# Third attention of a four-layer kernel: stacked score products and probabilities as the stationary side

### What does this kernel compute?

```python
# third cross attention: x (8*256 x 128), context (8*256 x 96)
HEADS = 8
DIM_HEAD = 128
ATTN_MATRIX_SCALE = 1.5
SCALE = DIM_HEAD ** (-0.5)
qh = _split_heads(jnp.einsum('bnq,qi->bni', x, Wq))
kh = _split_heads(jnp.einsum('bmc,ci->bmi', context, Wk))
vh = _split_heads(jnp.einsum('bmc,ci->bmi', context, Wv))
sim = jnp.einsum('hid,hjd->hij', qh, kh) * SCALE
mean = jnp.mean(sim, axis=-1, keepdims=True)
sim = (sim - mean) * ATTN_MATRIX_SCALE + mean
attn = jax.nn.softmax(sim, axis=-1)
out = jnp.einsum('hij,hjd->hid', attn, vh)
...
return jnp.einsum('bni,iq->bnq', out, Wout) + bout
```

### What does the change do?

Only layer 2 calls the new function; its block loop is unrolled. The three score products become one sum of 289 rows in three parts: K1 with S1 (128 rows: high keys with high queries, and 32 rows of low queries), K2 with S2 (128 rows), K3 with S3 (33 rows, the maximum row among them). S and K are put together by DMA. K3 and S3 are held twice, at partitions 0 and 64, and the two key tiles of a unit take one each, into two banks. In the weighted sum the 128x128 probabilities are the stationary side, and the context (high and low parts side by side, 226 columns; or the high part, 97) is the moving side, so the sum comes out with queries on the partitions. It is copied out by ScalarE and VectorE, added up on GpSimd, turned by four f32 transposes, and projected. GpSimd takes half of each low-part subtraction. Maxima run two blocks ahead and share one bank after the first two blocks.

```diff
                 attention_small_heads(nc, M)
                 gathered_projection(nc, M)
+            elif n == 2:
+                attention_wide(nc, M, n)
             else:
                 attention(nc, M, n)
...
     M.ct_lo = sb("ctxT_lo", [DC, NTOK], F16)
-    M.cv_hi = sb("ctx_hi", [P, NT, P], F16)
-    M.cv_lo = sb("ctx_lo", [P, NT, P], F16)
+    M.cv = sb("ctx_hi_lo", [P, NT, 232], F16)
+    M.cv_hi, M.cv_lo = M.cv[:, :, 0:P], M.cv[:, :, DA + 1:DA + 1 + P]
     M.A_hi = [n and sb(f"A{n}_hi", [P, L.H, DC], F16) for n, L in enumerate(LAYERS)]
     M.A_lo = [n and sb(f"A{n}_lo", [P, L.H, DC], F16) for n, L in enumerate(LAYERS)]
...
+def attention_wide(nc, M, layer):
+    L = LAYERS[layer]
+    NB = L.H * NQ
+    UQ = NT // 2
+    NU = NB * UQ
+    JOB, MAXB, UB = 6, 7, 4
+    VW = DA + 1
+    MAXS = NT
+    ps, A_hi, A_lo, C = M.ps, M.A_hi[layer], M.A_lo[layer], M.C[layer]
...
+        K1, K2, K3 = (sb(f"keys{i}", [P, NTOK], F16) for i in range(3))
+        S1, S2, S3 = (sb(f"queries{i}", [P, 4, QB], F16) for i in range(3))
+        QL = sb("q_lo", [DC, 2, QB], F16)
+        p = sb("p", [P, 2, 2 * QB], F32)
+        p_hi = sb("p_hi", [P, 3, 2 * QB], F16)
+        p_lo = sb("p_lo", [P, 3, 2 * QB], F16)
+        mpart = sb("max_part", [P, 2, MAXS], F32)
+        nmax = sb("neg_max", [P, 2, TQ], F16)
...
+                def stack(b):
+                    c = b % 4
+                    sp.wait_ge(qhi_done, b + 1)
+                    sp.dma_start(S2[64:P, c, :], S1[0:64, c, :]).then_inc(stacked[c], 16)
+                    sp.dma_start(S3[0:32, c, :], S1[64:DC, c, :]).then_inc(stacked[c], 16)
+                    sp.wait_ge(q_done, b + 1)
+                    sp.dma_start(S1[DC:P, c, :], QL[0:32, b % 2, :]).then_inc(stacked[c], 16)
+                    sp.dma_start(S2[0:64, c, :], QL[32:DC, b % 2, :]).then_inc(stacked[c], 16)
...
+            @block.tensor
+            def _(pe):
...
+                def max_scores(b, k):
+                    t, kb = divmod(k, NQ)
+                    if k == 0:
+                        pe.wait_ge(qhi_done, b + 1)
+                    step = MAXS * b + k
+                    bank = MAXB
+                    if b < 2:
+                        bank = (UB + 1, MAXB)[k % 2]
+                        if step >= 2:
+                            pe.wait_ge(m_done, step - 1)
+                    else:
+                        pe.wait_ge(m_done, step)
+                    nc.tensor.matmul(ps[:, bank, :], S1[0:DC, b % 4, t * P:(t + 1) * P],
+                                     M.ct_hi[0:DC, kb * QB:(kb + 1) * QB], start=True, stop=True
+                                     ).then_inc(m_ready, 1)
...
+                def scores(n):
+                    b, u = divmod(n, UQ)
+                    c = b % 4
+                    if n == 0:
+                        pe.wait_ge(keys_loaded, 6 * 16)
+                        pe.wait_ge(ones_set, 2)
+                    if u == 0:
+                        pe.wait_ge(stacked[c], 64 * (b // 4 + 1))
+                        pe.wait_ge(doubled[c], 16 * (b // 4 + 1))
+                    if n >= 2:
+                        pe.wait_ge(hi_done, n - 1)
+                    for i in range(2):
+                        o, ks = ps[:, 2 * (n % 2) + i, :], slice((2 * u + i) * P, (2 * u + i + 1) * P)
+                        nc.tensor.matmul(o, K1[:, ks], S1[:, c, :], start=True, stop=False)
+                        nc.tensor.matmul(o, K2[:, ks], S2[:, c, :], start=False, stop=False)
+                    for i in range(2):
+                        o, ks = ps[:, 2 * (n % 2) + i, :], slice((2 * u + i) * P, (2 * u + i + 1) * P)
+                        rows = slice(64 * i, 64 * i + 33)
+                        ins = nc.tensor.matmul(o, K3[rows, ks], S3[rows, c, :], start=False, stop=True)
+                    ins.then_inc(st_ready, 1)
+                def weighted(n):
+                    b, u = divmod(n, UQ)
+                    pe.wait_ge(lo_a, n + 1)
+                    pe.wait_ge(lo_b, n + 1)
+                    if u == 0 and b == 0:
+                        pe.wait_ge(m_done, 2 * MAXS)
+                    if u == 0 and b > 0:
+                        pe.wait_ge(ue_a, b)
+                        pe.wait_ge(ue_b, b)
+                    for i in range(2):
+                        kt = 2 * u + i
+                        for t in range(TQ):
+                            bank, at = UB + t // 2, (t % 2) * 2 * VW
+                            cols = slice(i * QB + t * P, i * QB + (t + 1) * P)
+                            nc.tensor.matmul(ps[:, bank, at:at + 2 * VW - 2], p_hi[:, n % 3, cols],
+                                             M.cv[:, kt, 0:2 * VW - 2], start=kt == 0 and t % 2 == 0, stop=False,
+                                             skip_group_check=True)
+                            ins = nc.tensor.matmul(ps[:, bank, at:at + DA], p_lo[:, n % 3, cols],
+                                                   M.cv[:, kt, 0:DA], start=False, stop=kt == NT - 1,
+                                                   skip_group_check=True)
+                    ins.then_inc(av_done, 1)
+                def turn(b):
+                    pe.wait_ge(us_done, b + 1)
+                    pe.wait_ge(r_done, min(b + 3, NB))
+                    if b >= 1:
+                        pe.wait_ge(o_done, 2 * b)
+                    for t in range(TQ):
+                        ins = nc.tensor.transpose(ps[0:DC, JOB, t * P:(t + 1) * P], us[:, b % 2, t, :], M.ident[:])
+                    ins.then_inc(t_ready, 1)
+                def project(b):
+                    h = b // NQ
+                    pe.wait_ge(t_done, b + 1)
+                    pe.wait_ge(q_done, min(b + 5, NB))
+                    for t in range(TQ):
+                        ins = nc.tensor.matmul(ps[:, JOB, t * D:(t + 1) * D], UT[:, b % 2, t * P:(t + 1) * P],
+                                               C[0:DC, h + 1, 0:D], start=True, stop=True)
+                    ins.then_inc(o_ready, 1)
+                for b in range(2):
+                    for k in range(MAXS):
+                        max_scores(b, k)
+                    if b == 0:
+                        max_row(0)
+                scores(0)
+                scores(1)
+                for b in range(NB):
+                    for u in range(UQ):
+                        n = UQ * b + u
+                        if is_block(b + 2):
+                            max_scores(b + 2, 2 * u)
+                        if is_unit(n + 2):
+                            scores(n + 2)
+                        if is_block(b + 2):
+                            max_scores(b + 2, 2 * u + 1)
+                        weighted(n)
+                        if u == 1 and is_block(b + 1):
+                            max_row(b + 1)
+                        if u == 2 and is_block(b - 1):
+                            turn(b - 1)
+                        if u == 3 and is_block(b + 3):
+                            query(b + 3)
+                        if u == 5 and is_block(b - 1):
+                            project(b - 1)
+                turn(NB - 1)
+                project(NB - 1)
+            @block.scalar
+            def _(act):
...
+                def exps(n):
+                    act.wait_ge(st_ready, n + 1)
+                    if n >= 2:
+                        act.wait_ge(lo_a, n - 1)
+                        act.wait_ge(lo_b, n - 1)
+                    if n >= 3:
+                        act.wait_ge(av_done, n - 2)
+                    s = ps[:, 2 * (n % 2):2 * (n % 2) + 2, :]
+                    nc.scalar.activation(p[:, n % 2, :].rearrange("p (b q) -> p b q", b=2), s, ACT.Exp,
+                                         scale=1.0 / QS).then_inc(p_done, 1)
+                    nc.scalar.activation(p_hi[:, n % 3, :].rearrange("p (b q) -> p b q", b=2), s, ACT.Exp,
+                                         scale=1.0 / QS).then_inc(hi_done, 1)
+                def u_first(b):
+                    act.wait_ge(av_done, UQ * (b + 1))
+                    if b >= 2:
+                        act.wait_ge(us_done, b - 1)
+                        act.wait_ge(rden_done, b - 1)
+                    nc.scalar.activation(UE[:, b % 2, 0:2, 0:2 * VW - 2],
+                                         ps[:, UB, 0:4 * VW].rearrange("p (t w) -> p t w", t=2)[:, :, 0:2 * VW - 2],
+                                         ACT.Copy).then_inc(ue_a, 1)
+                def turned(b):
+                    act.wait_ge(t_ready, b + 1)
+                    if b >= 2:
+                        act.wait_ge(o_ready, b - 1)
+                    nc.scalar.activation(UT[:, b % 2, :], ps[0:DC, JOB, :], ACT.Copy).then_inc(t_done, 1)
...
+                for b in range(NB):
+                    for u in range(UQ):
+                        n = UQ * b + u
+                        if is_unit(n + 2):
+                            exps(n + 2)
+                        if u == 1 and is_block(b + 1):
```

(84 more changed lines are left out.)

120 lines of the change are left out of this document (added).

### Where does the old version spend its time?

One profiled execution on the slowest core, in us unless ns is written; L12 is line 12 of the kernel. 1 busy time (PEld: TensorE's weight loads), 2 busy tenths in 40 slices (PEclk: granted clock), 3 DMA queues, 4 the chain that ended last, 5 costly groups with the idle time before them and its releaser, 6 DMA issues. The chain is left out here.

```text
span 2744.6 us, 47864 instructions
## 1 busy us (share of the span) xinstructions
PE 2376.1 (87%) x16584; PEld 1443.5 (53%) x16585; DVE 2006.3 (73%) x3978; ACT 1505.0 (55%) x2022; POOL 170.8 (6%) x162
## 2 busy tenths in 40 slices
PE   3698359999789986999999999999769969999777
PEld 3343148888556651444444444444346638888644
DVE  2675648888668876787778788885447758888778
ACT  1266227777455541566566666666548836777511
POOL 2100010000022211000000000000012210000000
PEclk9689569999899995999999999999979979999889
DMA  5001000000010000000000000000010000000000
GB/s 137 0 7 12 15 1 1 0 0 0 1 59 23 11 1 0 1 1 1 1 1 1 1 1 1 1 1 1 0 32 24 8 1 1 0 0 0 1 17 25
DMA packets 58145, 26.70 MB, mean 10 GB/s; under 512 B 38443, under 2 KB 54003, under 8 KB 57654
## 3 DMA queue, kind: packets, MB, share of 16 engines
q1 hardware_dynamic: 53396, 22.15, 3.3%
q10 hardware_dynamic: 4610, 2.71, 0.4%
HBM read 22.75 MB, written 2.10 MB: 9 GB/s over the span
## 5 line engine op out<-in xcount | busy, mean ns | idle before, releaser
L1009 ACT ACTIVATE at_p<-ps 128x1024 f32<-128x1024 f32 x384 | 393.3, 1024 | 435.5 <-PE ps L915 435.4
L1097 DVE TENSOR_TENSOR at_p_lo<-at_p,at_p_hi 128x1024 f16<-128x1024 f32 x384 | 468.6, 1220 | 146.1 <-ACT at_p_hi L1011 145.8
L1011 ACT ACTIVATE at_p_hi<-ps 128x1024 f16<-128x1024 f32 x384 | 390.6, 1017 | 0.0
L1064 DVE TENSOR_REDUCE at_max_part<-ps 128x1 f32<-128x512 f32 x512 | 341.3, 687 | 49.1 <-PE ps L889 44.6
L925 PE MATMUL ps<-at_p_hi,ctx_hi 128*128 128x256 f16 (+1 forms) x1024 | 336.1, 328 | 12.4 <-DVE at_p_lo L1097 9.5
L913 PE MATMUL ps<-at_q_hi,ctxT_hi 97*128 97x256 f16 (+1 forms) x1024 | 337.1, 329 | 0.0
L914 PE MATMUL ps<-at_q_hi,ctxT_lo 96*128 96x256 f16 (+1 forms) x1024 | 336.4, 329 | 0.0
L915 PE MATMUL ps<-at_q_lo,ctxT_hi 96*128 96x256 f16 (+1 forms) x1024 | 333.9, 326 | 0.0
L927 PE MATMUL ps<-at_p_lo,ctx_hi 128*128 128x256 f16 (+1 forms) x1024 | 332.9, 325 | 0.0
L926 PE MATMUL ps<-at_p_hi,ctx_lo 128*128 128x256 f16 (+1 forms) x1024 | 332.6, 325 | 0.0
L1700 DVE TENSOR_TENSOR ex_hidden_lo<-ex_hidden,ex_hidden_hi 128x512 f16<-128x512 f32 x256 | 195.4, 766 | 64.1 <-ACT ex_hidden L1657 63.8
(11 more groups left out here) (252 smaller groups left out, 4015.1 us busy)
## 6 DMA issues: line engine op xcount, KB each, us to landing
ex_w_raw<-in_L_w SPq DMA_DIRECT2D x8, 512.0 KB, 3.2
ex_w<-in_L_w SPq DMA_DIRECT2D x16, 256.0 KB, 2.8
ex_w_raw<-in_L_w SPq DMA_DIRECT2D x8, 256.0 KB, 2.6
raw<-in_L_q SPq DMA_DIRECT2D x3, 512.0 KB, 10.4
raw<-in_L_o SPq DMA_DIRECT2D x3, 512.0 KB, 12.3
raw<-in_L_k SPq DMA_DIRECT2D x3, 384.0 KB, 7.6
raw<-in_L_v SPq DMA_DIRECT2D x3, 384.0 KB, 9.5
ex_w_raw<-in_L_w SPq DMA_DIRECT2D x9, 128.0 KB
```

The source lines that it names most:

```text
L1009: nc.scalar.activation(p[par][:].rearrange("p (b q) -> p b q", b=2), s, ACT.Exp, scale=1.0 / QS).then_inc(exp_done, 1)
L1011: nc.scalar.activation(p_hi[par][:].rearrange("p (b q) -> p b q", b=2), s, ACT.Exp, scale=1.0 / QS).then_inc(exp_done, 1)
L1064: nc.vector.tensor_reduce(mpart[:, k:k + 1], ps[:, BANKS[b], :], AX.X, ALU.max).then_inc(job_free[b], 1)
L1097: nc.vector.tensor_tensor(p_lo[par][:], p[par][:], p_hi[par][:], ALU.subtract).then_inc(plo_done, 1)
```

### How long did it take before?

| what | value |
|---|---|
| measured, median of 3 | 2751.98 us |
| the profiled execution's own time | 2746.5 us |
| its span | 2744.6 us |
| TensorE matmul busy | 2376.1 us (87%) |
| VectorE busy | 2006.3 us (73%) |
| ScalarE busy | 1505.0 us (55%) |
| GpSimd busy | 170.8 us (6%) |
| mean granted TensorE clock | 0.922 |
| L1064 maximum, 128x512, 1300 to 2100 us | mean 687 ns |
| L1011 f16 exponential, 128x1024, 1300 to 2100 us | mean 1017 ns |
| L1547 GpSimd subtraction 128x512 (expert weights) | mean 1155 ns |
| L1057 VectorE query subtraction 96x512, 1300 to 2100 us | mean 685 ns |

### What was expected?

TensorE was taken to bound the third attention: units 833 us, start 28 and some 8, end 8, together 877 us, 54 less than before. So the kernel was predicted at 2700 us, range 2655 to 2750.

### What happened to the run time?

Faster: a run takes 3.1% less time than it did.

The kernel after takes 2666.09 us, the median of 4 runs (2664.91 to 2667.32), the kernel before 2752.25 us beside it. The ratio is 0.9687, 95% interval 0.967 to 0.9704: 86 us faster. The span of the profiled execution is 2662.8 us; before it was 2744.6. Ratios leave out slow executions: one of four of the kernel with the context stationary again took 3561.51 us at a granted clock of 0.64, and one of seven of the kernel before, run beside it, 2991.15 at 0.799.

The account below looks back on a forecast made before the run.

Parts of the forecast that it names:

- the waits for VectorE: Third attention: VectorE waits in order for queries and projections at two places of a block, adding 0.08 us a unit.
- the two spans that were compared: Third attention's length: 931 us before (about 1042 to 1973 us) against a forecast 877 us after, 54 less.
- The weighted pair: Weighted sum on TensorE: eight pairs of 226 and 97 columns at 0.15 us each, second limited by weight load, 1.20 us.
- Stacked scores: Scores on TensorE: the K3 pair costs 0.22 us and about 0.2 for going in and out, hardly less than two in a row.
- VectorE's share: VectorE per unit: two maxima, half of the 1.22 us subtraction and its jobs, about 2.4 us, so not the bound.
- the strongest way to a slower kernel: VectorE, slowed beside GpSimd, delays the maxima bank: unit 3.6 us, stage 960, kernel 2781; slower by over 0.2% had chance 0.13.
- The start: Ahead of the third attention's units: only 32 maxima at half clock, 28 us, with some 8 for queries; before, 64, about 56 us.
- The steady part: Third attention's units: 240 at 3.28 us and 16 without maxima at 2.85, 833 us.

### Why was the prediction right on the side and the range, and what it had wrong?

The prediction was 2700 us, 2655 to 2750; measured were 2666.09 us. The side and the mechanism in the large (TensorE bounds the third attention, its unit gets shorter, and so does the start) were right; the gain was 86 us where 52 were forecast. Mis-sized were the weighted sum (too dear) and the waits for VectorE (too cheap), and the two spans that were compared began and ended at unlike places.

**The main cause.** The third attention takes 868.3 us instead of 956.3, 88.0 us less. Of that, 28.0 us come from the start: two blocks of maxima ahead of the first unit instead of four, at half clock. With 32 maxima put back there, the kernel took 2690.75 us and the stage 24.8 us more, 22.9 of them ahead of the units; the other 5.1 of the 28.0 weren't tested. The rest is the unit, 3.21 us instead of 3.44, and 56.4 us of it come from two parts that work together: the weighted sum with the probabilities as the stationary side, which takes TensorE 1.01 us a unit instead of 1.30, and the subtraction shared with GpSimd, which lets VectorE give the bank of maxima back in time. With both undone the stage was 924.7 us; with only the turned sum in place 911.6; with only the shared subtraction 910.3; with both 868.3. Neither is worth more than 15 us alone. The reason shows where TensorE takes the next maximum directly behind a weighted sum, from 1200 to 1800 us: with the short, turned sum and VectorE subtracting alone it starts 0.57 us after the last weighted matmul, with the subtraction shared 0.19; with the longer sum 0.30 and 0.22. The 3.6 us that are left (88.0 − 28.0 − 56.4) are the net of the other changes, the unrolled loop, the stacked scores and the single bank of maxima among them.

**The weighted pair was mis-sized.** The prediction put a pair of matmuls of the weighted sum at 0.15 us, with 226 and 97 columns and the second held up by its weight load. The high part has 194 columns, and pairs began 0.127 us apart: 1.01 us a unit, not 1.20. No run shows a weight load that holds such a matmul up: the next one began 0.043 us after the 97-column one, and at 2.4 GHz the 291 columns of a pair alone take 0.121 us. "TensorE: Matmul & The Clock Gate" of the Trainium skill, in the section on the back-to-back issue gap, gives N/2.4 + 2.5 ns at full clock for N columns, as the gap of a matmul by itself; an estimate by that page is 83.3 + 42.9 = 126 ns for the pair, and the trace agrees. The same section warns that this under-counts at few columns; the trace doesn't bear that out here.

**Stacked scores: right.** The prediction said that the last part of the scores, two matmuls of 33 rows on different row groups that run at once, costs hardly less than two matmuls in a row, 0.42 us. The pair ran at once, with about 0.1 us on either side, 0.41 us in all. With three separate products instead, the kernel took 2673.81 us and the stage 7.9 us more; with the third part on all 128 rows 2673.04 us. The Trainium skill's page "TensorEngine Tiling (Array Packing)", under key properties, says that changing the tiling mode drains TensorE; the two gaps of 0.1 us agree, and they are gone from the trace with all 128 rows.

**VectorE's share: not the bound, but its waits were put too low.** The prediction counted half of the 1.22 us subtraction, so 2.4 us of VectorE a unit, and took VectorE as one that doesn't bound, with 0.08 us of waits. Its half took 1.04 us, not 0.61, beside GpSimd, and about 0.19 us of each unit's 3.21 was TensorE waiting. VectorE was 80% busy in the steady part, and still its order set waits: with VectorE doing the whole subtraction the kernel took 2708.42 us, and a unit got 0.17 us longer, at 82% busy. That is the mechanism that the prediction had named as the strongest way to a slower kernel, at work in a milder form; the shared subtraction holds it down. Waits of TensorE's weight loads for the maxima went from 38.6 us in 230 units to 82.9 in 218, but they aren't the price by themselves: behind the longer sum they rise from 46.0 to 78.2 us when the sharing is undone, and the stage only by 14.4.

**The start: right.** Forecast were 36 us from the first query matmul to the first exponential, 28 for the maxima and 8 for queries; it took 34.4 (1047.53 to 1081.9 us). For before it had 56 us for 64 maxima; first to last they took 56.8 (1043.3 to 1100.0 us). That 56 doesn't follow from the 18 matmuls in 20 us that it names, which would be 71: the window that it read begins before the first maximum.

**The steady part.** Forecast were 833 us; the units took 812 from the first exponential to the last weighted matmul (1081.9 to about 1894). The first 240 units came 3.20 us apart instead of 3.28, which is the 0.19 us of the weighted pairs less 0.11 of waits. The 16 at the end, most of them without maxima, took 43 us instead of 46.

**Unlike spans.** The prediction set 877 us for after against 931 for before. The 877 began at the first query matmul and had 8 us behind the last unit; the 931 began at the first maximum and ended at the last score matmul. From the first query matmul to the last weighted one the kernel before took 935 us (1041.0 to about 1976), and the prediction's own figures without those 8 give 869, so 66 us less and not 54. These 12 us, the 21 of the steady part and 2 of the start make up, within 1 us, the difference to the 88 of the stage.

### What carries over to other kernels?

Where one side of a product is narrow (97 or 194 columns here) and the other wide, make the wide one stationary in pieces of 128: TensorE pays for moving columns, 8 × 291 instead of 6 × 512 a unit, as long as weight loads stay hidden. A shorter unit on the bounding engine only pays if the engine that frees its buffers can follow: test the two parts alone and together, since here the turned sum alone gave 13 us, the shared subtraction alone 14, and both gave 56. The maxima ahead of the first unit were paid in full (22.9 us for 32), so start with the fewest blocks that the pipeline needs.

### What did the runs show of the hardware?

At full clock matmuls of 194 and 97 columns in turn, each with new 128x128 weights, started 0.127 us a pair; the loads, 97 ns each in the records, did not add to it.

Going from a matmul over 128 rows to a pair over 33 rows at partitions 0 and 64, which ran at once, took TensorE 0.31 us from start to start, and from the pair to the next over 96 rows 0.32, where 512-column matmuls else start 0.22 us apart. These two times 0.1 us ate nearly all of the overlap.

A VectorE subtraction of 512 columns took 0.68 us with GpSimd idle and up to 1.56 us beside it. In the unit around 1564 us of the kernel after, GpSimd's subtraction ended at 1564.55 us and VectorE's, begun at 1564.20, at 1565.09, 0.54 us after it. It was so in 183 of the 256 units: VectorE began while GpSimd was at work and ended 0.54 to 0.55 us after it, whether it had begun 0.34 us before GpSimd's end or 1.0. In 14 units VectorE began first, by under 0.2 us; it then took 0.70 us, and GpSimd, 1.16 us else, 1.66. So the second of the two stood still until the first was nearly or wholly through. The Trainium skill's page "SBUF — State Buffer", under its terms, says that the two share a port pair which one of them holds for a whole instruction; these rows agree. So half of the columns cost VectorE 1.04 us in the mean, and still sharing was worth 43 us with the turned sum, and 14 without it.

At the start of the attention the granted clock stayed at 0.50 (1.2 GHz) from 1060 to 1080 us with TensorE 83% busy by the records; with 32 more maxima it stayed at 0.50 until 1110 us. It came up with the first units (0.90 from 1080 to 1100 us in the kernel after).
